# A sparse two-layer graph kernel: the first layer's weight product ahead of the scan of the matrix, and sum, norm and turn of each tile inside it

**Profile.** One profiled execution on the slowest core, in us unless ns is written; L12 is line 12 of the kernel. 1 busy time (PEld: TensorE's weight loads), 2 busy tenths in 40 slices (PEclk: granted clock), 3 DMA queues, 4 the chain that ended last, 5 costly groups with the idle time before them and its releaser, 6 DMA issues. The chain is left out here.

```text
span 885.7 us, 14757 instructions
## 1 busy us (share of the span) xinstructions
PE 641.4 (72%) x3863; PEld 529.0 (60%) x3863; DVE 708.5 (80%) x2248; ACT 475.2 (54%) x1028; POOL 522.8 (59%) x630
## 2 busy tenths in 40 slices
PE   1487778777687877778764676527998859989973
PEld 1476778777687866777664574315665445555552
DVE  4999999999999999999980973036689478887874
ACT  3767576675766667676650110014565446655653
POOL 2477777676777767677776410177777777750000
PEclk9996655556755566655565655858999969999997
DMA  4546455463545546454511460122222222220001
GB/s 189 194 137 221 138 200 178 162 214 132 214 151 187 186 155 220 130 209 155 182 36 31 133 94 5 7 55 53 50 53 52 49 61 47 55 53 1 13 14 34
DMA packets 37218, 98.48 MB, mean 111 GB/s; under 512 B 11047, under 2 KB 27712, under 8 KB 33075
## 3 DMA queue, kind: packets, MB, share of 16 engines
q1 hardware_dynamic: 26322, 75.68, 25.0%
q0 software_dynamic: 10848, 22.24, 11.2%
HBM read 93.65 MB, written 4.25 MB: 111 GB/s over the span
## 5 line engine op out<-in xcount | busy, mean ns | idle before, releaser
L1288 POOL DMA_INDIRECT maskT<-node_table,idx_all x160 | 164.1, 1026 | 83.0 <-issue 44.8
L357 POOL DMA_INDIRECT G<-in_x,idx x160 | 157.9, 987 | 75.2 <-DVE idx L440 35.4
L570 PE MATMUL psT<-identb,sg 128*128 128x128 bf16 x1024 | 122.6, 300 | 90.9 <-ACT sg L517 90.9
L570 PEld LDWEIGHTS psT<-identb,sg 128*128 128x128 bf16 x1024 | 101.5, 139 | 104.3 <-issue 102.1
L387 DVE FIND_INDEX8 pos<-pay,A 128x8 uint32<-128x1024 f32 x128 | 155.8, 1218 | 0.0
L528 ACT ACTIVATE maskT<-psT 128x1024 bf16 (+1 forms) x128 | 129.9, 1015 | 12.7 <-PE psT L570 12.6
L517 ACT ACTIVATE sg<-A 128x1024 bf16<-128x1024 f32 x128 | 134.0, 1047 | 0.0
L345 POOL TENSOR_SCALAR S<-iota,rec,wt 128x128 f32<-128x128 f32 x160 | 124.6, 786 | 0.0
L1688 PE MATMUL psS<-maskT 128*128 128x256 f32 x384 | 99.7, 413 | 20.3 <-DVE maskT L1396 20.3
L1688 PEld LDWEIGHTS psS<-maskT 128*128 128x128 f32 x384 | 76.1, 205 | 33.8 <-DVE maskT L1396 23.1
L597 PE MATMUL psY<-S,G 128*128 128x128 f32 x320 | 78.9, 433 | 16.5 <-POOL S L345 10.7
(11 more groups left out here) (217 smaller groups left out, 1280.1 us busy)
## 6 DMA issues: line engine op xcount, KB each, us to landing
A<-in_adj SPq DMA_DIRECT2D x32, 2048.0 KB, 8.8
G<-in_x,idx POOLq DMA_INDIRECT x160, 6.6
maskT<-node_table,idx_all POOLq DMA_INDIRECT x160, 2.7
xt<-in_x SPq DMA_DIRECT2D x32, 64.0 KB, 8.5
H<-in_x SPq DMA_DIRECT2D x8, 256.0 KB, 3.4
node_table<-H SPq DMA_DIRECT2D x8, 256.0 KB, 7.3
out<-H SPq DMA_DIRECT2D x7, 256.0 KB, 2.3
out<-H SPq DMA_DIRECT2D x2, 128.0 KB, 1.8
```

Of the source, the lines that this page charges most:

```text
L357: pool.indirect_dma_start(G[:, 1 - b, c, :], None, x_d[:, :], bass.IndirectOffsetOnAxis(ap=idx[:, 1 - b, c:c + 1], axis=0))\
L570: last = pe.transpose(psT[:, g % 2, j * P:(j + 1) * P], sg[:, g % 2, j * P:(j + 1) * P], m["identb"][:, :])
L1288: pool.indirect_dma_start(G[:, t % GB, c, :], None, padded_d[:, :], bass.IndirectOffsetOnAxis(ap=e["idx"][:, t, c:c + 1], axis=0))\
```

**Timings so far.**

| | before |
|---|---|
| median of 3 runs | 888.96 us |
| the profiled execution's own time | 887.42 us |
| its span | 885.7 us |
| VectorE busy | 708.5 us (80%) |
| TensorE busy | 641.4 us (72%) |
| GpSimd busy | 522.8 us (59%) |
| ScalarE busy | 475.2 us (54%) |
| mean granted TensorE clock | 0.735 |

**Reference program.**

```python
# x: (4096, 128) f32.  adj: (4096, 4096) f32, about 5 entries a row (a random pattern made symmetric, and the diagonal)
def layer0(z, dist, W, B):                       # weighted sum over neighbours
    msg = z @ W + B
    sens = exp(-(1/dist - 1)**2 / (2 * 0.5 * 0.5))
    return where(dist < 1, sens, 0) @ msg
def layer1(h, adj, ...):
    dn = diag(adj); adj0 = adj with its diagonal taken out
    edge = gru(adj0 @ h, h, edge weights)
    def head(W, a):                              # 3 heads
        hW = h @ W
        hp, hm = (adj0 > 0) @ hW, (adj0 < 0) @ hW
        e_plus  = leaky_relu(concat(hp, hm) @ a)
        e_minus = leaky_relu(concat(hm, hp) @ a)
        att = softmax(where(adj0 > 0, e_plus, where(adj0 < 0, e_minus, -9e15)))
        return (att * adj0) @ hW
    node = gru(mean of the heads, h, node weights)
    return dn * edge + dn * node
x = layernorm(x + layer0(x, adj, W, B))
return layernorm(x + layer1(x, adj, ...))
```

**Modification.** The rows of x are loaded at the start; x is turned, multiplied by the layer's weights, biased, and stored to DRAM as "messages", each with its sum over 128 columns as column 129. The edges then gather messages instead of rows of x, so that the weighted sum of a tile is already the layer's output; x is added in the same accumulation. Each tile's mean comes from column 129, its variance from ScalarE, and its normalised rows are stored, turned and multiplied into `V` inside the loop. The selection matrices have 64 columns instead of 128 (6 windows instead of 5 chunks). A second small product gives each row's middle, ranks are absolute, and the distance of an edge to the middle of its row's range is compared over 320 instead of 640 places. The diagonal is loaded by its own DMA. The loops of TensorE, GpSimd and SyncE are unrolled. The weights' loads and turns of the second layer sit at the loop's end.

Core of the diff (dense fallbacks, buffers and names left out):

```diff
@@ constants: SyncE at the start
+        sp.dma_start(W0[:, 0:P], d["L0_gnn_W"]).then_inc(bufs["s_w0"], 16)
...
+        for i, s in enumerate(bufs["s_part"]):
+            sp.dma_start(X[:, 8 * i:8 * i + 8, :], rows[:, 8 * i:8 * i + 8, :]).then_inc(s, 16)
+        load_rows(sp, m, bufs, d["adj"], 0)
+def load_rows(sp, m, bufs, adj_d, t):
+    diagonal = adj_d.rearrange("a b -> (a b)")[bass.ds(t * P * (N + 1), P, step=N + 1)]
+    sp.dma_start(m["rec_all"][:, t, RECS - 1:RECS], diagonal.unsqueeze(1), allow_slow_non_contiguous=True)\
+        .then_inc(s, 16)
+    sp.dma_start(half_of(m, t % 2), adj_d[t * P:(t + 1) * P, :]).then_inc(s, 16)
@@ extract: SyncE
+        for g in range(NG):
+            sp.wait_ge(s_ms, g + 1)
+            sp.dma_start(msg_d[...], msg[:, g * FOUR:(g + 1) * FOUR, :]).then_inc(s_mst, 16)
+        sp.wait_ge(s_mst, 16 * NG)
+        for t in range(1, NT + 5):
+            if t < NT:
+                if t >= 2:
                     sp.wait_ge(s_scan, t - 1)
                     sp.wait_ge(s_sign, SEG * (t - 1))
+                load_rows(sp, m, bufs, adj_d, t)
@@ extract: GpSimd, one step
-                pool.tensor_scalar(S[:, b, CHUNKS, :], m["ident"][:, :], wt[:, b, CHUNKS:CHUNKS + 1], None, ALU.mult)
-                for c in range(CHUNKS):
-                    last = pool.tensor_scalar(S[:, b, c, :], m["iota"][:, 0:P], rec[:, b, at:at + 1],
-                                              wt[:, b, c:c + 1], ALU.is_equal, ALU.mult)
+            for v in range(WINDOWS):
+                last = pool.tensor_scalar(S[:, b, v, :], m["iota"][:, side * HALF:(side + 1) * HALF],
+                                          m["rec_all"][:, t, RROW * CHUNKS + c:RROW * CHUNKS + c + 1],
+                                          wt[:, b, c:c + 1], ALU.is_equal, ALU.mult)
+        def power(t, b):
+            pool.wait_ge(s_var, t + 1)
+            pool.tensor_tensor(rstd[:, at], rstd[:, at], m["power"][:, 0:1], ALU.pow).then_inc(s_rs, 1)
+            pool.tensor_scalar(shift[:, at], negm[:, at], rstd[:, at], ROOT, ALU.mult, ALU.mult).then_inc(s_shift, 1)
+        def step(t, b, h):
+            clear(t + 1, 1 - b, h + b)
+            keep_scan(t - 1, 1 - b)
+            windows(t - 2, b)
+            power(t - 3, 1 - b)
+            gather(t - 1, 1 - b)
@@ extract: VectorE, one step (t scanned, t-1 packed, t-2 weighed)
-                ch.mark(dve.tensor_tensor(recs[:, RSLOT, :], m["edge1"][:, :], ed[:, :, BASE], ALU.subtract))
-                ch.mark(dve.tensor_reduce(cnt[:, :], there[:, :], AX, ALU.add))
-                dve.tensor_copy(m["rec_all"][:, t - 1, :], rec[:, a, :])
-                dve.tensor_reduce(m["full"][...], pay[:, b, VAL + 7:VAL + CAND:8], AX, ALU.max)
-                dve.tensor_scalar(less[:, :], psB[:, 0:1], -1.0, m["lead"][:, :], ALU.mult, ALU.add)
-                ch.mark(dve.tensor_scalar(half[:, :], cnt[:, :], 0.5, None, ALU.mult))
-                dve.tensor_copy(m["cnt"][:, bass.ds(t, 1)], cnt[:, :])
-                dve.scalar_tensor_tensor(middle[:, :], half[:, :], -1.0, less[:, :], ALU.mult, ALU.add)
-                dve.tensor_tensor(m["ends"][...], pay[:, b, BASE:BASE + 1], cnt[:, :], ALU.add)
-                ch.mark(dve.tensor_scalar(q[:, a, :], q[:, a, :], -1.0, None, ALU.add))
-                dve.tensor_tensor(q[:, a, :], q[:, a, :], q[:, a, :], ALU.mult).then_inc(s_q, 1)
-                dve.tensor_scalar(Q[:, :], Q[:, :], half[:, :], None, ALU.is_lt)      # 640 columns
+                dve.tensor_scalar(pay[:, b, BASE:MID + 1], psB[:, 0:2], 1.0, None, ALU.add).then_inc(s_mid, 1)
+                dve.reciprocal(q[:, a, :], z[:, a, :]).then_inc(s_q, 1)
+                dve.scalar_tensor_tensor(rank, posf[:, :], pay[:, b, BASE:BASE + 1], there[:, :], ALU.add, ALU.mult)
+                ch.link(find(3))
+                dve.sem_inc(s_scan, 1)
+                dve.wait_ge(s_dist, t + 1)
+                dve.tensor_scalar(Q[:, :], Q[:, :], posf[:, CAND - 1:CAND], None, ALU.is_lt)   # 320 columns
+                dve.tensor_tensor(key, pos[:, :], m["segoff"][:, :], ALU.add).then_inc(s_pay, 1)
@@ extract: ScalarE, one step
+            sign(t, b, 0); keep(t - 1, 3); diagonal(t - 2, b)
+            sign(t, b, 1); keep(t, 0);     spread_of(t - 3, 1 - b)     # mean and variance of a tile
+            sign(t, b, 2); keep(t, 1);     keep_h(t - 4)
+            sign(t, b, 3); keep(t, 2);     normalise(t - 3, 1 - b, h - 2 + b)
+            expo(t - 1, 1 - b)                                         # square, then exp
+            act.wait_ge(s_mid, t + 1)
+            act.activation(Q[:, :], m["iota"][:, 0:HALF_EDGES], ACT.Abs, bias=pay[:, b, MID:MID + 1], scale=2.0)
@@ extract: TensorE
+            hand_over(t - 1, 1 - b)        # 6 products of 64 rows x 91 columns; before: 5 of 128 x 98
+            values(t - 5); turn_h(t - 4, b)
             turn(t, b, h)                  # 32 transposes of the sign mask
-            for c in range(CHUNKS + 1): pe.matmul(psY[:, b, 0:P], rows, S[:, b, c, :], ...)
-            for c in range(CHUNKS + 1): pe.matmul(psY[:, b, P:P + 1], S[:, b, c, :], m["ones"][:, 0:1], ...)
+            pe.matmul(out, m["yT"][:, t, :], m["eye"][:, :], start=True, stop=False)
+            pe.matmul(out, SD[:, b, :], mt[:, b, :], start=False, stop=False)
+            for v in range(WINDOWS):
+                last = pe.matmul(psY[side * HALF:(side + 1) * HALF, b, 0:SUM], S[:, b, v, :], G[:, b, v - side, :], ...)
@@ build: first_norm is run only in the dense fallback (first_norm_dense)
-            w = first_norm(nc, root, ctx, sb, ps, sem, m, d, table_d, padded_d)
```

More of the change, by code:

```diff
@@ L90, in over, with all_steps, half_of @@
     return isinstance(t, int) and t >= n
-def all_steps(eng, step):
-    for t in range(4):
+def all_steps(eng, step, more):
+    for t in range(6):
         step(t, t % 2, t // 2)
-    with eng.Fori(2, NT // 2) as i:
+    with eng.Fori(3, NT // 2) as i:
         step(2 * i, 0, i)
         step(2 * i + 1, 1, i)
[L100 to L112, removed]
+    for t in range(NT, NT + more):
+        step(t, t % 2, t // 2)
 def spread(ap, axis, shape):
     return ap.unsqueeze(axis).broadcast_to(shape)
+def half_of(m, b):
+    return m["A"][:, b * N:(b + 1) * N]
 def build(nc, d, out):
@@ L146, in build @@
         m["ones"] = sb("ones", [P, 1], F32)
+        m["minus"] = sb("minus", [P, 1], F32)
+        m["power"] = sb("power", [P, 4], F32)
         m["segoff"] = sb("segoff", [P, CAND], F32)
@@ L191, in build, with gru_weights, place, constants @@
                     attention(nc, ctx, sb, ps, sem, m, w, e, padded_d, out)
-def constants(nc, ctx, sb, sem, m):
+def gru_weights(m):
+    region, at = half_of(m, 0), [0]
+    def place(*shape):
+        n = 1
+        for x in shape:
+            n *= x
+        ap = region[:, at[0]:at[0] + n]
+        at[0] += n
+        assert at[0] <= N
+        if len(shape) == 2:
+            return ap.rearrange("p (a b) -> p a b", b=shape[1])
+        if len(shape) == 3:
+            return ap.rearrange("p (a b c) -> p a b c", b=shape[1], c=shape[2])
+        return ap
+    w = {"V": m["V"], "bias8": m["bias8"], "H": half_of(m, 1).rearrange("p (t c) -> p t c", c=P)}
+    w["gatW"] = place(HEADS, P)
+    w["ih"] = place(2, 3 * P)
+    w["hh"] = place(2, 3 * P)
+    w["raw"] = place(4, 3, P)
+    w["bi"], w["bh"], w["bsum"] = place(P), place(P), place(P)
+    return w
+def constants(nc, ctx, sb, sem, m, bufs, d):
     oi = sb("own_i", [P, 1], I32, ctx)
@@ L254, in extract @@
     pay = sb("pay", [P, 2, PAY], F32, ctx)
[L255 to L263, removed]
+    Q = sb("Q", [P, HALF_EDGES], F32, ctx)
+    eo = sb("eo", [P, CHUNKS, KEPT], F32, ctx)
+    kv = sb("kv", [P, CHUNKS, 2, KEPT], F32, ctx)
     idx = sb("idx", [P, 2, CHUNKS], U32, ctx)
@@ L275, in extract @@
     psY = ps("psY", [P, 2, 512], F32, ctx)
-    dsum = ps("dsum", [P, P], F32, ctx)
-    s_adj = [sem(f"s_adj{b}", ctx) for b in range(2)]
+    psH = ps("psH1", [P, 512], F32, ctx)
+    psTf = psT[:, :, :].rearrange("p b j -> p (b j)").bitcast(F32).rearrange("p (b j) -> p b j", b=2)
+    psV = psH[:, P:P + NT * 2 * HEADS].rearrange("p (t k) -> p t k", k=2 * HEADS)
+    pa, pwa, pbias = psB[:, 16:22], psB[:, 24:30], psE[:, 0, 0:8]
+    s_adj, s_part, s_w0 = bufs["s_adj"], bufs["s_part"], bufs["s_w0"]
@@ L279, in extract @@
+    s_xt, s_xc, s_mp, s_ms, s_mst = (sem(n, ctx) for n in ("s_xt", "s_xc", "s_mp", "s_ms", "s_mst"))
+    s_we, s_at, s_ac, s_wo, s_wac = (sem(n, ctx) for n in ("s_we", "s_at", "s_ac", "s_wo", "s_wac"))
     s_x = [sem(f"s_x{b}", ctx) for b in range(2)]
+    s_tab = [sem(f"s_tab{b}", ctx) for b in range(2)]
     s_gath = [sem(f"s_gath{b}", ctx) for b in range(2)]
[L281 to L285, removed]
@@ L303, in extract, with has @@
+    bias_loads = []
+    for j, gru in enumerate(("edge", "node")):
+        of_x = d[f"L1_gnn_{gru}_bih"].rearrange("(g p) -> g p", p=P)
+        of_h = d[f"L1_gnn_{gru}_bhh"].rearrange("(g p) -> g p", p=P)
```

(281 more changed lines are left out.)

452 lines of the change are left out of this document (243 added, 209 removed).

**Outcome.** The edit cost 1.7% of the run time.

The change makes the kernel slower: 903.36 us median (901.1 to 905.7) against 888.92 us, ratio 1.017, 95% interval 1.0148 to 1.0192. The profiled execution spans 902.7 us, before 885.7 us. All engines but ScalarE are busy for less time than before: VectorE 626.0 us (708.5), TensorE 629.4 (641.4), GpSimd 489.4 (522.8); ScalarE 497.7 (475.2).

The account below looks back on a forecast made before the run. The prediction took the scan loop to be bound by VectorE, busy 378.5 of 390 us. From 889 us it took 43 for the loop and 59 behind it, added 8 remaining there and 18 at the front: 813 us, range 783 to 846.

Parts of the forecast that it names:

- VectorE's work would fall to about 12.1 us a tile: Scan loop: with fewer small operations and cheaper passes, VectorE alone comes to about 12.1 us a tile, from 13.9.
- the comparison of half the width: VectorE in the scan loop: the comparison of distances, 0.55 us, has half its width, so 0.25 us less a tile.
- the two products over the record: VectorE in the scan loop: these two products become 12% less, saving 0.15 us a tile.
- the rest: VectorE in the scan loop: 13 of 27 small operations go, the smallest, 0.08 us apart, saving about 1.0 us a tile.
- 25.7 us for two tiles: Scan loop: 14.7 us from search to end of step plus 11 us to the next step's last search; 12.9 each.
- The strongest way to slower: Scan loop: chain through GpSimd's power and ScalarE's norm closes within one tile, 15.5 us, 902 us; chance of slower 0.07.
- 4.1 us from landing to the power's end: GpSimd in the scan loop: diagonal cleared, six windows at half of 0.79 us, then the power, 4.1 us in all.
- 59 us leave the path behind the loop, 8 stay: Behind the loop: weight product, sums, norm and turns leave, 59 us; last tile's norm, store and turn remain, some 8.
- 18 us at the front: Before VectorE's first scan: 32 transposes and 32 products delay its start from 13 to near 31 us, adding 18.
- The 13.2 us of the first norm's products: Front of the kernel: 32 products of line 769's kind take 13.2 us at half clock, half that at full.
- 43 us saved in the loop: Scan loop: a tile taken at 12.7 us, so 1.35 us times 32 tiles saves 43 us.

**Why the prediction was wrong.**

The prediction said 813 us (783 to 846), faster; measured are 903.4 us, 1.7% slower.

**The main cause.** The change puts a wait for the next tile's rows ahead of GpSimd's windows and power, and a wait for the norm that follows them ahead of the next load of rows on SyncE. So load, landing, clearing of the diagonal, windows, power, norm and store form one closed round of 15.63 us that a tile must go through before the next load is issued. It is longer than the 13.9 us that a tile took before, whatever VectorE does. With GpSimd's clearing of the diagonal alone moved behind windows and power, and the same work, the kernel took 845.0 us instead of 903.4. With the round opened at SyncE instead, by storing the rows one turn later, it took 878.6 us. With only ScalarE's distances freed from the norm, which leaves the round closed, it took 908.1 us.

The link that closes the round stands in SyncE's program, in lines that the core of the diff leaves out; in one turn of its loop the store comes last, just ahead of the load of the next turn:

```python
for t in range(1, NT + 5):
    ...
        load_rows(sp, m, bufs, adj_d, t)
    ...
    if t >= 4 and t < NT + 4:
        sp.wait_ge(s_h, t - 3)                # the norm of tile t - 4
        sp.dma_start(table_d[(t - 4) * P:(t - 3) * P, 0:P], hrow[:, t % 2, :]).then_inc(s_tab[t % 2], 16)
```

The Trainium skill says in "DMA: Bandwidth & Descriptors", section "Anatomy of one DMA — SWDGE (gpsimd) path", that "any semaphore wait happens on the issuing sequencer before dispatch". The section is about GpSimd's path; on SyncE the trace agrees: the load is issued only after the store, on average 2.1 us after the search that frees its buffer, against 0.09 us in the kernel that stores one turn later.

**Point by point.**

- *VectorE's work would fall to about 12.1 us a tile.* Near: it is busy 11.9 us a tile, was 13.5. The terms are less exact than their sum: the comparison of half the width gave 0.17 us (priced 0.25), the two products over the record 0.05 (0.15), and the rest, by difference, 1.4 (1.0).
- *A tile's rows land, then come clear, windows, power, norm and distances; 25.7 us for two tiles, so 12.9 each.* This is the step that failed. The order on GpSimd and ScalarE was read rightly, but the forecast let the next load's issue wait "for the last search two tiles back" alone. On SyncE the store of the table stands ahead of that issue and waits for the norm of the step just ended, and with that the chain closes over one tile: 15.63 us measured.
- *The strongest way to slower: the chain closes within one tile, 15.5 us, 902 us.* This is what happened, at 15.6 us and 903.4; slower by any way had been given a chance of 7%. The prediction names the chain but not SyncE's store as the link, and does not add up its 15.5 us. That 902 comes so near is in part luck: 1.6 us more for each of 32 tiles is 51 us, not 46, and so 907.
- *4.1 us from landing to the power's end.* Too small: 5.0 us. A window over half the columns was put at half of 786 ns and takes 576, so six take 3.4 us.
- *59 us leave the path behind the loop, 8 stay.* Near: the way from last search to the attention's first gather is 46.1 us shorter, against 51.
- *18 us at the front.* Near: 14.2. The 13.2 us of the first norm's products were taken as those at half clock, while the granted clock over them (487 to 508 us) was 0.66.
- *43 us saved in the loop.* Wrong in sign: +47.7 us. The sum has a slip of its own: from 13.9 to 12.7 us is 1.2 us a tile, 38 us in 32 tiles. With GpSimd's clearing moved behind windows and power the loop is 12.5 us shorter than before (432.9 against 445.4), less than a third of the forecast, and a tile takes 13.5 us instead of 12.7. The forecast had no term for TensorE in the loop. In that kernel's trace TensorE and ScalarE form a round of their own, 14.0 us at a granted clock of 0.50 and 12.3 where it was 0.78; that this sets the 13.5 us is read from the trace and not shown by a run.

**What to carry to other kernels.**

When work of an older tile is moved into a loop, write down for every engine, the DMA-issuing one too, which wait stands ahead of which operation, and look for a round that closes: a load that waits for a result that waits for the last load's landing. Its length is then the loop's period, and less work on the busiest engine buys nothing; here every engine idled for at least 23% of the loop. It was opened by order alone: waits for the newest data go behind the work on older tiles, and no store's wait ahead of the next load. Of a long wait, ask when it ends against the other waits for the same thing: SyncE sat at the store's wait for over 270 us both where it cost much and where it cost nothing. When one round is opened, look for the next: the loop came down to 13.5 us a tile, not to the 11.9 us of VectorE's work.

**What the runs showed of the hardware.**

On GpSimd, half the columns is far from half the time: the compare and multiply took 786 ns over 128 columns and 576 over 64, and the power 1,016 ns for four columns (first norm, before) and 573 for one. A DMA of 128 single numbers issued just ahead of the 2 MB of rows hardly changed their landing: from issue to GpSimd's first operation on them, where GpSimd waited for them, it is 9.1 us on average (25 loads, 8.4 to 10.3), against 9.0 before (27 loads).
